# Attention in a transformer layer: inverse row sums spread by a matmul, scaled on VectorE, and row maxima from three score terms

## The diff under test

MAX_TERMS goes from 1 to 3, so the tile whose maximum is taken is computed from all three terms. The inverse of the row sums is split into a high and a low part in float32r, and two DMAs write these into partitions 0, 1 and 64, 65 of inv_row. A matmul with the constant matrix spread (ones in those rows) writes the inverse to every partition of ps_p, in place of the DMAs that broadcast a row to inv. The scaling moves from GpSimd to VectorE, which reads ps_p and ot_raw. ot_raw gets a third buffer. The places of the ps_p users in the units are dealt out anew: spread 0, output 0, spread 1 and output 1 in units 5, 6, 7 and 8, the sums of chunk 0 in unit 9 instead of 7, and the values' projection and the turned h in units 10 and 11. Two tensor copies in VectorE's splitting become tensor_tensor with min of a value with itself.

```diff
--- before.py
+++ after.py
@@ -36,7 +36,7 @@
     m for t in range(CT, TILES) for m in ((t, 0, BANK, False), (t, BANK, (t + 1) * P - BANK, True))]
 PROJECTIONS = ((KEYS, 0), (QUERIES, 0), (QUERIES, 1), (KEYS, 1))
 PROJECT_AT = (0, 1, 3, 4)
-MAX_TERMS = 1
+MAX_TERMS = 3
 DIAGONALS = CH * CT
 ADDS = STEPS - CH
 RING = 4
@@ -271,10 +271,10 @@
         turned_max = sb("turned_max", [P, TILES, 2, KQ], F32R)
         probs_t = sb("probs_t", [P, RING, 2, BANK])
         sums = sb("sums", [P, 1 + 2, 2, BANK])
-        ot_raw, ot = sb("ot_raw", [P, CH, BANK]), sb("ot", [P, CH, BANK])
+        ot_raw, ot = sb("ot_raw", [P, 1 + 2, BANK]), sb("ot", [P, CH, BANK])
         sum_row, sum_col = sb("sum_row", [P, CH, BANK]), sb("sum_col", [P, CH, BANK // KQ])
-        inv_col, inv_row, inv = (sb("inv_col", [P, CH, BANK // KQ]), sb("inv_row", [P, CH, BANK]),
-                                 sb("inv", [P, CH, BANK]))
+        inv_col, inv_parts = sb("inv_col", [P, CH, BANK // KQ]), sb("inv_parts", [P, CH, 2, BANK // KQ], F32R)
+        inv_row, spread = sb("inv_row", [P, CH, BANK], F32R), sb("spread", [P, P], F32R)
         zeros = sb("zeros", [P, ZERO_COLS])
 
         def ps(name, shape):
@@ -285,7 +285,7 @@
         ps_o = ps("ps_o", [P, BANK])
         ps_p = ps("ps_p", [P, BANK])
 
-        attention_weights(nc, sem, ident, ident_bf, mask_bf, ones_r, ones_c, turned_max, w_q, w_k, w_v, w_o, w_hi, w_lo,
+        attention_weights(nc, sem, ident, ident_bf, mask_bf, ones_r, ones_c, turned_max, inv_row, spread, w_q, w_k, w_v, w_o, w_hi, w_lo,
                           wv_hi, wv_lo, wot, probs_t, ps_st, zeros)
 
 
@@ -299,7 +299,8 @@
         op_full, acc_done = sem("op_full"), sem("acc_done")
         attn_full, x_done, x_added, h_steps = sem("attn_full"), sem("x_done"), sem("x_added"), sem("h_steps")
         row_done, inv_done = sem("row_done"), sem("inv_done")
-        col_in, row_in, inv_in = [[sem(f"{name}{ch}") for ch in range(CH)] for name in ("col_in", "row_in", "inv_in")]
+        inv_full, inv_steps = sem("inv_full"), sem("inv_steps")
+        col_in, row_in = [[sem(f"{name}{ch}") for ch in range(CH)] for name in ("col_in", "row_in")]
         pool_waits = sem("pool_waits")
 
         def sequences(eng, one_pass):
@@ -326,12 +327,9 @@
                     by_lane = sum_row[0:P:KQ, ch, :].rearrange("a (i e) -> a i e", i=KQ)
                     sp.dma_start(sum_col[:, ch, :], by_lane).then_inc(col_in[ch], 16)
                     sp.wait_ge(inv_done, it * CH + ch + 1)
-                    by_lane = inv_row[0:P:KQ, ch, :].rearrange("a (i e) -> a i e", i=KQ)
-                    sp.dma_start(by_lane, inv_col[:, ch, :]).then_inc(row_in[ch], 16)
-                    sp.wait_ge(row_in[ch], it * 16 + 16)
-                    for rows in heads:
-                        one = inv_row[rows.start:rows.start + 1, ch, :].unsqueeze(1).to_broadcast([1, KQ, BANK])
-                        sp.dma_start(inv[rows, ch, :], one).then_inc(inv_in[ch], 16)
+                    for k in range(2):
+                        by_lane = f32(inv_row[k:P:KQ, ch, :]).rearrange("a (i e) -> a i e", i=KQ)
+                        sp.dma_start(by_lane, f32(inv_parts[:, ch, k, :])).then_inc(row_in[ch], 16)
 
                 def one_pass(b, r, cur, nxt, prv, turn):
                     it = b * PAIRS + r
@@ -350,27 +348,13 @@
                         pool.wait_ge(on, value)
                         pool.sem_inc(pool_waits, 1)
 
-                def scale_rows(it, ch):
-
-                    wait(inv_in[ch], it * 32 + 32)
-                    wait(raw_done, it * CH + ch + 1)
-                    wait(op_full, it * CH + ch + 1 - CH)
-                    nc.gpsimd.tensor_tensor(ot[:, ch, :], ot_raw[:, ch, :], inv[:, ch, :], ALU.mult).then_inc(ot_done, 1)
-
                 def one_pass(b, r, cur, nxt, prv, turn):
                     it = b * PAIRS + r
-                    if not cur and prv:
-                        for ch in range(CH):
-                            scale_rows(it - 1, ch)
                     for u in range(STEPS if cur else 0):
                         ch, kb = UNITS[u]
                         off = first_query(ch, kb)
                         slot = probs_t[:, u % RING]
                         total = sums[:, 0 if ch == 0 else 1 + r % 2]
-                        if prv and u == 1:
-                            scale_rows(it - 1, 0)
-                        if prv and u == 8:
-                            scale_rows(it - 1, 1)
                         wait(exp_done, it * STEPS + u + 1)
                         if kb >= CT * ch:
                             d = slot[:, :, off:off + P]
@@ -500,6 +484,11 @@
                     for hd, cols in enumerate(heads):
                         last = mm(ps_p[cols, :], ones_c[:], sums[:, 0 if ch == 0 else 1 + par, hd, :], start=True, stop=True)
                     last.then_inc(sum_full, 1)
+
+                def spread_inverse(it, ch):
+
+                    wait(row_in[ch], it * 32 + 32)
+                    mm(ps_p[:], spread[:], inv_row[:, ch, :], start=True, stop=True).then_inc(inv_full, 1)
 
                 def output(it, p, ch):
 
@@ -571,27 +560,40 @@
                                 wait(qk_ready, it * 4 + 8)
                             else:
                                 wait(row_done, it * CH)
+                            spread_inverse(it - 1, 0)
+                        if i == 6 and prv:
                             output(it - 1, (r - 1) % PAIRS, 0)
-                        if i == 6 and closing:
+                        if i == 7 and prv:
+                            if closing:
+                                wait(x_done, b * CH + 1)
                             wait(acc_done, it * CH - 1)
-                            finish(0)
-                        if i == 9 and nxt:
+                            spread_inverse(it - 1, 1)
+                        if i == 8 and prv:
+                            output(it - 1, (r - 1) % PAIRS, 1)
+                        if i == 9 and cur:
                             if prv:
                                 wait(acc_done, it * CH)
-                            elif cur:
-                                wait(row_done, it * CH + 1)
                             else:
-                                wait(qk_ready, 4)
-                            turn_max(it + 1, 0)
+                                wait(qk_ready, it * 4 + 8)
+                            add_lanes(it, par, 0)
+                        if i == 10 and (filling or turn):
+                            wait(shift_done, it * CH + 3)
                         if i == 10 and filling:
-                            wait(v_done, v_base + 1)
-                            project_v((r + 1) % PAIRS, 1)
+                            project_v((r + 1) % PAIRS, 0)
                         if i == 10 and turn:
+                            wait(h_ready, b + 2)
+                            turn_h(0, ps_p)
+                        if i == 10 and closing:
+                            wait(acc_done, it * CH)
+                            if nxt:
+                                wait(shift_done, it * CH + 3)
+                            finish(1)
+                        if i == 11 and filling:
+                            wait(v_done, v_base + 2)
+                            project_v((r + 1) % PAIRS, 2)
+                        if i == 11 and turn:
                             wait(ht_ready, b * CH + CH + 1)
                             turn_h(1, ps_p)
-                        if i == 11 and filling:
-                            wait(v_done, v_base + 3)
-                            project_v((r + 1) % PAIRS, 3)
 
 
                         v = i - PV_AT
@@ -603,37 +605,23 @@
                             if cur:
                                 wait(shift_done, it * CH + 2)
                             else:
-                                wait(acc_done, it * CH - 2)
+                                wait(row_done, it * CH - 1)
                             add_lanes(it - 1, 1 - par, 1)
-                        if i == 7 and cur:
-                            if closing:
-                                wait(x_done, b * CH + 1)
-                            elif prv:
-                                wait(acc_done, it * CH - 1)
-                            else:
-                                wait(qk_ready, it * 4 + 8)
-                            add_lanes(it, par, 0)
-                        if i == 8 and prv:
+                        if i == 6 and closing:
+                            wait(acc_done, it * CH - 1)
+                            finish(0)
+                        if i == 9 and nxt:
                             if cur:
                                 wait(row_done, it * CH + 1)
                             else:
-                                wait(x_done, b * CH + 1)
-                            output(it - 1, (r - 1) % PAIRS, 1)
-                        if i == 9 and filling:
```

(88 more changed lines are left out.)

## The computation

```python
x = L0_attn_x_BSE                                  # (4, 1024, 128), float32
mod = (_silu(L0_c) @ L0_wmod).reshape(L0_c.shape[0], 6, 1, -1)
sa, ca, ga, sb, cb, gb = (mod[:, 0], mod[:, 1], mod[:, 2], mod[:, 3], mod[:, 4], mod[:, 5])
...
h = _layernorm(x, axis=-1) * (1 + ca) + sa
x = x + ga * _L0_attn_ref(h, w_q, w_k, w_v, w_o)   # 16 heads of 64, causal
h = _layernorm(x, axis=-1) * (1 + cb) + sb
x = x + gb * _L0_ffn_ref(h, ...)                   # 32 experts, top 4, and a shared expert

def _L0_attn_ref(x_BSE, w_q, w_k, w_v, w_o):
    ...
    logits_BSHM = jnp.einsum('BSHK,BMHK->BSHM', q_BSHK, k_BMHK) / math.sqrt(Kq)
    ...
    probs_BSHM = jax.nn.softmax(logits_BSHM + mask, axis=3)
    out_BSHK = jnp.einsum('BSHM,BMHK->BSHK', probs_BSHM, v_BMHK)
    return jnp.einsum('BSHK,EHK->BSE', out_BSHK, w_o)
```

## Where the time went without the edit

| | before |
|---|---|
| median of 3 runs | 1922.11 us |
| profiled execution, time | 1925.97 us |
| profiled execution, span | 1924.2 us |
| TensorE matmul busy | 1507.4 us (78%) |
| VectorE busy | 972.1 us (51%) |
| ScalarE busy | 645.9 us (34%) |
| GpSimd busy | 992.8 us (52%) |
| mean granted TensorE clock | 0.885 |

### Its profile

The page is one execution under the profiler, slowest core; times in us unless marked ns, Lnnn a source line. Parts: engine busy times, 40 slices in busy tenths (PEclk is TensorE's granted clock), DMA queues, the critical chain, the costliest instruction groups (busy, mean ns, idle before and its releaser), DMA issues. The chain is left out here.

```text
span 1924.2 us, 30741 instructions
## 1 busy us (share of the span) xinstructions
PE 1507.4 (78%) x9197; PEld 868.6 (45%) x9199; DVE 972.1 (51%) x1697; ACT 645.9 (34%) x1058; POOL 992.8 (52%) x949
## 2 busy tenths in 40 slices
PE   2289998999799899979989999899846099989900
PEld 1154444444444444444444444444414087766700
DVE  5244444545344464534446454444325855766763
ACT  2034443444344344434434444344324122111100
POOL 0035556655555664645555566655630077727475
PEclk6579999999899999989989999999966599999955
DMA  3603223232223223222322323232324022646522
GB/s 95 262 1 17 14 13 17 13 15 15 14 13 15 15 13 18 13 14 14 17 13 13 17 13 17 13 15 15 17 12 133 3 67 86 191 139 166 157 74 57
DMA packets 113602, 87.66 MB, mean 46 GB/s; under 512 B 26240, under 2 KB 97440, under 8 KB 113440
## 3 DMA queue, kind: packets, MB, share of 16 engines
q1 hardware_dynamic: 101504, 55.37, 26.3%
q0 software_dynamic: 8192, 16.79, 3.1%
q10 hardware_dynamic: 3744, 13.50, 1.8%
HBM read 32.67 MB, written 35.65 MB: 36 GB/s over the span
## 5 line engine op out<-in xcount | busy, mean ns | idle before, releaser
L790 DVE TENSOR_REDUCE part_max<-ps_mx 128x2 f32<-128x1024 f32 (+3 forms) x384 | 367.8, 958 | 482.6 <-PE ps_mx L467 274.9
L692 ACT ACTIVATE probs_t<-ps_st 128x1024 f32<-128x1024 f32 (+3 forms) x384 | 311.3, 811 | 522.7 <-PE ps_st L447 476.6
L394 POOL TENSOR_TENSOR sums<-sums,probs_t 128x1024 f32<-128x1024 f32 (+3 forms) x256 | 415.7, 1624 | 59.8 <-POOL probs_t L377 36.2
L492 PE MATMUL ps_o<-probs_t,v_two 128*64 128x512 f32 (+3 forms) x1536 | 339.0, 520 | 12.1 <-POOL probs_t L377 12.1
L377 POOL TENSOR_SCALAR_AFFINE_SELECT probs_t<-probs_t 128x256 f32<-128x256 f32 x256 | 107.1, 418 | 260.7 <-ACT probs_t L692 260.6
L358 POOL TENSOR_TENSOR ot<-ot_raw,inv 128x512 f32<-128x512 f32 x64 | 81.2, 1269 | 255.4 <-DMA inv<-inv_row 255.2
L447 PE MATMUL ps_st<-q_hi,k_hi 64*128 64x512 f32 (+2 forms) x768 | 181.5, 469 | 13.2 <-issue 13.2
L1309 POOL DMA_INDIRECT sorted_h<-h,slot x128 | 122.8, 960 | 127.9 <-POOLq L981 89.2
L447 PEld LDWEIGHTS ps_st<-q_hi,k_hi 64*128 64x128 f32 x768 | 74.5, 191 | 235.4 <-issue 174.8
L1319 POOL DMA_INDIRECT fetched<-sorted_y,slot x128 | 123.1, 961 | 90.9 <-issue 38.4
L394 POOL TENSOR_TENSOR sums<-probs_t 128x768 f32<-128x768 f32 x64 | 134.9, 2108 | 67.4 <-ACT probs_t L692 67.3
(11 more groups left out here) (215 smaller groups left out, 2423.0 us busy)
## 6 DMA issues: line engine op xcount, KB each, us to landing
inv<-inv_row SPq DMA_DIRECT2D x128, 128.0 KB, 7.5
sorted_h<-zeros ACTq DMA_DIRECT2D x24, 512.0 KB, 5.5
rows<-sorted_h SPq DMA_DIRECT2D x48, 256.0 KB
sorted_y<-y_rows SPq DMA_DIRECT2D x48, 256.0 KB, 2.2
xs<-in_L_attn_x_BSE SPq DMA_DIRECT2D x4, 512.0 KB, 7.0
raw<-in_L_ffn_gate_w SPq DMA_DIRECT2D x8, 256.0 KB, 3.2
raw<-in_L_ffn_up_w SPq DMA_DIRECT2D x8, 256.0 KB, 3.7
raw<-in_L_ffn_down_w SPq DMA_DIRECT2D x8, 256.0 KB, 4.2
```

Of the source, the lines that this page charges most:

```text
L394: nc.gpsimd.tensor_tensor(total[:, :, off:BANK], before[:, :, off:BANK], slot[:, :, off:BANK], ALU.add).then_inc(added, 1)
L492: last = mm(ps_o[cols, off:BANK], v_two[:, p // 2 % 2, kb, p % 2, cols], probs_t[:, u % RING, hd, off:BANK], start=(kb == 0), stop=(kb == ...
L692: nc.scalar.activation(probs_t[:, u % RING, :, off:BANK], ps_st[:, u % 2, :, off:BANK], ACT.Exp).then_inc(exp_done, 1)
L790: nc.vector.tensor_reduce(part_max[:, :, m], ps_mx[:, :, 0:n], AX.X, ALU.max, negate=True).then_inc(max_done, 1)
```

## On the chip

About level: a run takes 0.35% more time than it did.

The changed kernel took 1926.67 us (median of 15 runs) against 1921.14 us for the kernel before (15 runs beside them). The ratio is 1.0035, with a 95% interval of 1.002 to 1.005: slower by about 7 us.

What follows compares the result with a forecast made beforehand. The prediction took TensorE, busy about nine tenths of the attention stage, to set the pace. Added work +163, waits removed -95, new waits +5 and clock -55 gave +18 us, so 1940 us, range 1900 to 1985 us.

Steps and rivals of the forecast that it cites:

- sign: Whole kernel: predicted slightly slower, +18 us; chances 0.58 slower, 0.27 faster, 0.15 within 0.3%.
- The cost of the terms and of the spread matmul: TensorE, attention stage: two more terms per maximum tile and 64 spread matmuls, all on the path, about +163 us.
- their 143 us: TensorE, 384 maximum tiles: two added terms at 0.186 us each on average, 384 x 0.372 = 143 us.
- The waits: TensorE: 95 us of waits removed, including some in the last pass, against 5 us of new ones.
- The two waits that the forecast named: TensorE: output projection on GpSimd's scaled rows, 79.0 us, and values on GpSimd's mask, 11.0 us; nearly all removed.
- new waits: VectorE's scaling from PSUM, some 45 us in sum, mostly hidden behind matmuls; 5 us allowed.
- The cause named for the largest wait: Output projection's 79.0 us wait for scaled rows: GpSimd in turn waits for the broadcast DMA of the inverses.
- The clock: TensorE's granted clock: a deficit of 0.06 over 1290 us is 77 us, of which about 55 us comes back.
- once the long waits are gone: Condition for the 55 us of clock: TensorE's long waits vanish; clock was 0.57 right after one for the projection.
- The sum: Whole kernel: +163 - 95 + 5 - 55 = +18 us, predicted 1940 us.

## Afterwards

### Why the prediction was right in sign and wrong in size

The attention stage can be taken apart in each kernel. Its length is the time from the first to the last result of the output projection that VectorE adds up. Standing time is TensorE's idle time in it. The clock's loss is TensorE's busy time in each window of 1 us times one less the granted clock of that window, summed up, so that a low clock while TensorE stands isn't counted twice. What is left is work at the full clock. Each line is one profiled execution. With windows of 2 us the losses come out up to 2 us lower. "New path" is everything in the change but the two score terms: the spread matmul, VectorE's scaling, the third buffer, the new places of the users of ps_p and the split with min.

| kernel | length | standing | clock's loss | work | whole kernel, median |
|---|---|---|---|---|---|
| before, 1 term | 1266.6 | 146 | 61 | 1060 | 1921.1 |
| new path, 1 term | 1188.6 | 60 | 41 | 1087 | 1846.8 |
| new path, 2 terms | 1213.1 | 49 | 11 | 1153 | 1876.0 |
| before, 3 terms | 1296.0 | 93 | 13 | 1190 | 1957.1 |
| new path, 3 terms (the change) | 1261.7 | 38 | 6 | 1218 | 1926.7 |
| new path, 1 term, four useless matmuls a pass | 1156.5 | 31 | 8 | 1118 | 1812.9 |
| before, 1 term, eight useless matmuls a pass | 1225.7 | 85 | 13 | 1128 | 1880.6 |

The table by stretch over the stage, of the kernel before and of the changed one (window and us, busy us of TensorE, its weight loads, VectorE, ScalarE and GpSimd, granted clock, DMA share, GB/s):

```profile
163.80:1430.40 1266.60, 1120.70 (x6960) 578.79 (x6958) 591.56 (x780) 506.81 (x732) 714.24 (x644) 0.94 0.30 15
...
168.40:1430.10 1261.70, 1224.05 (x8431) 677.68 (x8429) 626.89 (x966) 507.41 (x730) 634.40 (x580) 0.99 0.02 2
```

- **Main cause.** The change brought TensorE 158 us more work at the full clock (1060 to 1218 us) and took away 108 us of standing and 55 us of the clock's loss. The three nearly cancel: 5 us less in the stage in the profiled pair, and 5.5 us more for the whole kernel by the medians (a ratio of 1.0035).
- **The cost of the terms and of the spread matmul** was forecast at 163 us, from the spacing of like matmuls in the trace before. Measured 158 us in the stage: 131 us for the two terms (1218 less 1087) and 27 us for the new path (1087 less 1060). The spread matmuls alone are 26 us by their spacing of 0.41 us, above the 15 to 22 us forecast for them. Another 4.6 us lie ahead of the stage, whose first result comes at 168.4 us instead of 163.8 (at 168.1 us with the terms alone). The whole, 163 us, is the forecast, though the terms are some 7 us under their 143 us and the new path some 7 us over its share.
- **The waits are the term that missed in size.** They were forecast at 95 us gone and 5 us new, 90 us net; measured 108 us net. TensorE's waits in the stage (us in total, times, longest us), before and in the changed kernel:

```profile
PE ps_p L507 <- POOL ot L358: 93.4, 33, 7.5
PE ps_st L447 <- issue: 13.2, 2, 6.9
PE ps_o L492 <- POOL probs_t L377: 11.6, 13, 3.2
...
PE ps_mx L463 <- DVE part_max L790: 10.3, 12, 1.4
PE ps_p L475 <- DVE turned_max L809: 3.2, 3, 1.1
```

```profile
PE ps_p L459 <- DVE turned_max L793: 14.2, 30, 2.1
...
PE ps_st L431 <- issue: 5.7, 2, 2.8
PE ps_p L496 <- DVE ot L812: 3.4, 2, 2.7
```

The two waits that the forecast named, for GpSimd's scaled rows (ot) and for GpSimd's mask (probs_t), fell from 105 to 4 us, 6 us more than forecast, and new waits came to some 12 us instead of 5. The rest of the miss is what the sum put at nothing: the wait for VectorE's maxima (part_max) went from 10.3 us to none, and the standing under "issue" from 13.2 to 5.7 us. The cause named for the largest wait was right: without the wait for the broadcast DMAs, and with GpSimd's scaling kept, TensorE's wait for the scaled rows fell from 72.9 to 18.4 us (100 to 1300 us), and that kernel took 1852.8 us. Its users of ps_p kept their old places, so most of the fall of this wait doesn't need the new ones. Its wait for VectorE's maxima stayed at 11.6 us, where the new path with one term has 1.3 us, so that part comes from something else in the new path. What the new places alone do was not tried.

- **The clock** was forecast at 55 us back "once the long waits are gone". 55 us came back, but not for that reason: here the mechanism failed, and the size was right by luck. With the new path and one term the wait for the scaled rows is down to 3.4 us, and only 20 of the 61 us of loss had gone. With the terms alone, and 53 us of waits for the scaled rows still there, 48 us had gone. TensorE's clock can be at the lower of its two levels (1.2 of 2.4 GHz) for a while after shorter stands as well. In the one-term kernel it was granted 0.81 and 0.76 in 656 to 664 us, after stands of 0.38 and 1.13 us, and a group of four value matmuls that takes 1.08 us elsewhere took 1.98 us. It does not follow on every such stand: after one of 1.12 us, 39 us later in the same kernel, the same group took 1.08 us, at a granted clock of 1.00. What tells the two apart stays open.

```profile
656.52 0.39 PE L447 MATMUL ps_mx<-k_hi,q_hi 64*128 64x256 f32 x2 [0.38 <-DVE q_lo L765]
656.84 0.29 PE L451 MATMUL ps_mx<-mask_bf,ident_bf 128*128 128x128 bf16 x2
658.26 0.91 PE L459 MATMUL ps_p<-ident,turned_max 128*128 128x128 f32 x4 [1.13 <-DVE turned_max L793]
659.09 1.98 PE L476 MATMUL ps_o<-probs_t,v_two 128*64 128x512 f32 x4
...
697.28 0.66 PE L459 MATMUL ps_p<-ident,turned_max 128*128 128x128 f32 x4 [1.12 <-DVE turned_max L793]
697.86 1.08 PE L476 MATMUL ps_o<-probs_t,v_two 128*64 128x512 f32 x4
```

(TensorE's timeline of the one-term kernel; the stand before an instruction and its releaser are in brackets.) The Trainium skill, in "TensorE: Matmul & The Clock Gate", section "A second HAM failure mode: psum-queue depth-cycling", tells of another kernel whose matmul groups have frequent micro-idles between them, and in which the clock goes back and forth between its two levels; these rows agree.

- **That the loss is on the path** is shown by work added where TensorE stood. Four useless matmuls of 512 columns a pass in the one-term kernel with the new path brought it from 1846.8 to 1812.9 us and the clock of 700 to 1000 us from 0.96 to 0.99: in the stage 31 us more work, 30 us less standing and 33 us less of the clock's loss. Eight in the kernel before brought it from 1921.0 to 1880.6 us, and that clock from 0.94 to 0.98: 68 us more work, 61 us less standing and 48 us less loss. So both parts of the change are paid back in part by the clock: the new path by shorter stands, the terms by being work that fills the units.
- **Why the parts don't add up.** The new path alone is worth 3.8% (1846.8 us). The terms alone cost 1.9% (1957.1 us). Added, these would be about 36 us faster than before; together they are 7 us slower. Both draw on the same 146 us of standing and 61 us of clock, and what one has taken the other can't take. Alone they take 86 and 53 us of standing, together 108; alone 20 and 48 us of clock, together 55. That is also why the second term cost 29 us and the third 51 us, for 66 and 65 us of work in the account above: the second took 30 us of the clock's loss away, and the third found 11 us left and took 5.
- **The sum.** Forecast +163 - 90 - 55 = +18 us (1940 us). In the profiled pair +163 - 108 - 55, and 1 us less behind the stage, come to -1 us: the waits are the miss. By the medians it is +5.5 us, by the ratio +7 us, since the profiled execution of the kernel before was 4.8 us above its median and that of the changed kernel 2.0 us below. So the forecast was some 12 us too slow. What is left of the sum is smaller than the miss in one of its terms, and that the sign came out right is luck as well. The range of 1900 to 1985 us held the time.

### What to carry to other kernels

Where a change adds work to the engine that sets the pace and takes waits from it, account for standing, clock and work apart, and expect parts that fill the same gaps to gain less together than alone. On TensorE look at the granted clock around every stand of a microsecond, not only the long ones: here 146 us of standing time came with 61 us lost by the clock, and 60 us with 41 us, and dummy matmuls in the stands gave back 1.8 to 2.1%. This kernel with the new path of the inverses, one score term and such matmuls took 1812.9 us against 1926.7 us with three terms, so the terms are a price of 6%, to be paid only if the exactness of the maxima needs it.

### What the runs showed of the hardware that was not expected

A VectorE instruction of eight columns can take over 2 us. In the one-term kernel the stand before the turned maxima comes from it (VectorE's and GpSimd's timelines, start us, us):

```profile
656.39 1.25 DVE L787 TENSOR_TENSOR least<-part_max 128x8 f32<-128x8 f32 x1
657.67 0.33 DVE L791 TENSOR_TENSOR turned_max<-least 128x8 fp32r<-128x8 f32 x1
...
655.80 1.81 POOL L378 TENSOR_TENSOR sums<-probs_t 128x768 f32<-128x768 f32 x1
657.56 0.41 POOL L361 TENSOR_SCALAR_AFFINE_SELECT probs_t<-probs_t 128x256 f32<-128x256 f32 x1
```

VectorE's minimum (least) of two SBUF tensors ended at 657.64 us, with GpSimd's addition that ended at 657.61 us. In the kernel before, GpSimd stood idle at that place, waiting for the broadcast DMA, and the same minimum took 0.16 us, the median there (VectorE's and GpSimd's timelines of the kernel before; idle time and its releaser in brackets):

```profile
689.00 0.16 DVE L803 TENSOR_TENSOR least<-part_max 128x8 f32<-128x8 f32 x1
...
690.33 1.27 POOL L358 TENSOR_TENSOR ot<-ot_raw,inv 128x512 f32<-128x512 f32 x1 [4.61 <-DMA inv<-inv_row]
```

The minimum's mean was 0.25 us before, 1.20 us in the one-term kernel and 0.77 us in the changed one. The step that splits the maxima of the first chunk (turned_max from part_max) reached 2.13 us in the one-term kernel. Such times are not new with the change: in the kernel before, the second instruction of that split took 2.27 us at one place, with a GpSimd addition beside it.

```profile
661.79 2.27 DVE L809 TENSOR_TENSOR turned_max<-part_max,turned_max 128x8 fp32r<-128x8 f32 x1
...
661.64 2.38 POOL L394 TENSOR_TENSOR sums<-sums,probs_t 128x1024 f32<-128x1024 f32 x1 [0.55 <-ACT probs_t L692]
```

The Trainium skill, in "SBUF — State Buffer", section "Who interferes with whom", says that a VectorE instruction with two SBUF inputs contends with GpSimd's reads of SBUF; the rows agree. With the wait for the DMA gone, GpSimd's sums and the minimum fall together. TensorE's wait for the turned maxima grew from 4.0 to 12.7 us in the changed kernel (100 to 1390 us), and to 33.7 us with the new path and one term (100 to 1300 us). It is the missing wait that does it: in the kernel before with only the wait for the broadcasts taken away, the minimum's mean is 1.20 us as well, and TensorE's wait 34.2 us. It was not tried whether a maximum split without two SBUF inputs takes this wait away.
